# Moving the state-space products of layer 0 behind the last score maximum, with their PSUM bank lent to the maxima

## The chip, the cores and the metric

The kernel runs on the 8 cores of one Trainium2 chip, each core working on its own sequence of the batch with all the weights, and no core talks to another. The metric is the device time of the slowest core in microseconds (us). Each core has TensorE (PE, and PEld for its weight loads), VectorE (DVE), ScalarE (ACT), GpSimd (POOL) and SyncE (SP); PE writes into eight PSUM banks of 128x512 fp32, which only DVE and ACT read.

## The reference, cut to what matters

```python
xn = layernorm(x)
# state-space branch of layer 0
u, res = split(xn @ in_proj.T)
uc = conv(u) + conv_b
delta = softplus(uc @ dt_proj.T + dt_b)
gu = uc * sigmoid(delta)
state = 0.9 * state + 0.1 * gu[t]          # for each t of 512
s = states @ out_proj.T + res
# attention and experts of layer 0
x1 = layernorm(xn + mha(xn))               # 16 heads of 8, 512 tokens
moe = sum(comb[e] * (relu(x1 @ w1[e] + b1[e]) @ w2[e] + b2[e]) for e in range(8))
x = x + s * silu(layernorm(x1 + moe))
# layer 1: linear attention times silu of 15 experts and a shared unit, on layernorm(x)
```

## The kernel before, in words

All of it is one program, written out by hand. Each engine has a loop over the same **slots** `s` in `range(END)`, and tables at the top of the file say at which slot a step is issued. Within an engine the order is the slots' order, with the steps of one slot in the order of the loop's body; the engines meet only through semaphores. So a PE step that waits holds up everything behind it on PE.

**Attention.** The work is cut into 8 groups `n` (2 halves of the sequence by 4 groups of heads), with 8 items in each. At slot `s` below 64 `maxima(s)` on PE makes one 128x512 block of scores (L446), from which DVE takes the negated row maximum (L945, `nm`). PE turns the two-piece shift of a group (`shift`, L419 with `pad`), DVE adds it to the queries (L952), POOL spreads them over head strips (L1327, `qx`), and 16 slots after the maxima `scores(j)` makes the block again, transposed and shifted (L464); ACT takes its exponential (L764, `probs`). `weighted` (L476) multiplies probabilities and values: it stands in the table twice at slot 8n+21 and twice at 8n+25, so that four slots separate one pair from the next. ACT copies the result of a group (L893, `oT`), PE turns it back (L419 with `oT`), and DVE divides (L974, L977).

Maxima use banks 0 and 1 in turn: `maxima(i)` waits until DVE has read item i-2 (`s_read`). Scores use banks 2 and 3 in turn and wait for ACT in the same way. Bank 4 holds the weighted sums, 6 and 7 the small things. **Bank 5** (`ps_a`) is used one after the other by the key stacks of the first slots, by the state-space products, and then by the first four expert products.

**State-space branch** (`ssm_at`, one copy on each engine). PE makes z0 and z1, the step sizes of the two channel halves, in two 128x128x512 fp32 products each (L487, L489), p in two (L494, L496), res in one (L499), and turns the sum (L419 with `tap`, four blocks). Between them ACT takes two tanh (L772), DVE makes `gu` (L959), scans p (L964) and adds res (L967), and ACT copies the turned sum to `s_tok` (L788). `AT` gives their slots; `SECOND` is how many slots the second product of a pair comes after the first.

**Experts of layer 0.** Expert k of a half is `expert_up` (L553, four matmul records), relu on ACT (L814, `hz`), `expert_down` (L566, eight records, three slots after the up, `DOWN0`) and the weighted add on DVE (L1051). `MOE0` gives the slots of the ups of each half. The first four ups go to bank 5 so that they can run while scores still hold banks 2 and 3 (`EARLY`). In the same slots `post_at` does the projection, layer norm and gate of each half, and `SPLIT1` casts the weights of layer 1 on ACT and DVE (L900, L904, L1258).

**Behind them.** `TAIL0` and `GATE1` start the second layer norm and the gate of layer 1 relative to `MOE0`; then come the 34 units of layer 1 (L663 to L665, L678).

Of the kernel before, what the change touches and what calls it, by code (L numbers as in the profile page):

```python
# [14 lines left out]
ALU = mybir.AluOpType  # L15
ACT = mybir.ActivationFunctionType
AX = mybir.AxisListType.X
# [21 lines left out]
NI = H * NG  # L39
ITEMS = 8  # L40
# [3 lines left out]

EARLY = 4
WARM = [8, 1, 1]
ATT_END = ITEMS * NI + LAG + 6
MOE0 = [[ATT_END + o for o in (-14, -12, -10, -5, -2, 0, 3, 6)],  # L50
        [ATT_END + o for o in (11, 13, 16, 17, 19, 20, 22, 25)]]
UNITS = E1 + 2
FFN1 = [MOE0[1][-1] + 2, MOE0[1][-1] + 2 + 2 * UNITS]
END = FFN1[1] + 2 * UNITS + 16

AT = {"k1": 0, "q1": 1, "bo": 3, "k2": 5, "q2": 7, "k3": 11, "q3": 15, "conv": 7, "tables": 22, "z0": 29, "z1": 36, "p": 44,
      "res": 52, "s_turn": 58}
TAP = 3
SECOND = 4
SHIFT, OUTPUT = 10, LAG + 10  # L60
WEIGHTED = [LAG + 5, LAG + 5, LAG + 9, LAG + 9]
POST_AT = {"onT": 0, "on_sb": 1, "proj": 2, "r1": 2, "rstd1": 4, "z": 5, "turn2": 6, "x1": 7, "logits": 8, "group": 9,
# [53 lines left out]
def gc_uses():  # L116

    at = [(0, "bo")]
    for n in range(NI):
        at += [(ITEMS * n + SHIFT, f"shift{n}"), (ITEMS * n + OUTPUT + 1, f"ot{n}")]  # L120
    for h in range(H):
        at.append((GATE1[h] + GATE1_AT["cturn1"], f"cT1_{h}"))
        at.append((LIN_END + LIN2_AT["oT"] + 2 * h, f"loT_{h}"))
        at.append((GATE1[h] + GATE1_AT["bias1"], f"bias1_{h}"))
    return [n for _, n in sorted(at)]


VEC = [("bq", NG), ("bk", NG), ("mbq", NG), ("mbk", NG), ("mq", 1), ("mk", 1), ("conv_w", 8), ("conv_b", 2), ("dt_b", 2),
# [19 lines left out]
def build(nc, d, out):  # L148
    with ExitStack() as ctx:
# [227 lines left out]

        def ps_z(k):

            return ps_a if k < EARLY else ps_t[k % 2]  # L380

        def expert_of(u):

# [31 lines left out]
        def _(pe):  # L415
# [15 lines left out]
            def maxima(i):  # L431

                n, t, r = i // ITEMS, i % ITEMS // 4, i % 4
                h, g = n // NG, n % NG
                if i % ITEMS == 0 and h == 0:
                    pe.wait_ge(ga.read, ga.full(f"k{g}"))
                    pe.wait_ge(gb.read, gb.full(f"q{g}"))
                if i >= 2:
                    pe.wait_ge(s_read, i - 1)
                if n == 0:  # L440
                    q, k = qs[32 * r:32 * r + KS, g, t * P:(t + 1) * P], ks[32 * r:32 * r + KS, g, :]
                else:

                    pe.wait_ge(qm_made, n)
                    q, k = qm[:, n % 2, r, t * P:(t + 1) * P], ks[:, g, :]
                pe.matmul(ps_m[i % 2][:], q, k, start=True, stop=True).then_inc(s_made, 1)  # L446

            def shift(n):

# [30 lines left out]
            def ssm_at(s):  # L480
                for i in range(2):
                    if s == AT[f"z{i}"]:
                        if i == 0:
                            pe.wait_ge(conv_add, 6)
                            pe.wait_ge(w_ssm, 16 * 2)
                        pe.wait_ge(ga.read, ga.start(f"z{i}"))
                        pe.matmul(ps_a[:], w_dt[:, 0, i * P:(i + 1) * P], uc[:, 0, :], start=True, stop=False)  # L487
                    if s == AT[f"z{i}"] + SECOND:
                        pe.matmul(ps_a[:], w_dt[:, 1, i * P:(i + 1) * P], uc[:, 1, :], start=False, stop=True).then_inc(ga.made, 1)  # L489
# [48 lines left out]
            def expert_up(h, e):  # L538
# [3 lines left out]
                    pe.wait_ge(gb.read, gb.full(f"turn2_{h}"))  # L542
                if k == 0:
                    pe.wait_ge(w_moe0, 16 * 2)
                    pe.wait_ge(ga.read, ga.full("s_turn"))
                if k == EARLY:
                    pe.wait_ge(exp_done, ITEMS * NI)
                if 1 <= k < EARLY:
                    pe.wait_ge(z_sb, 2 * k)
                if k >= EARLY + 2:  # L550
                    pe.wait_ge(z_sb, 2 * (k - 1))
                for c in range(2):
                    mm = pe.matmul(ps_z(k)[:, SH * c:SH * (c + 1)], w1[:, e, c * P:(c + 1) * P], x1T[:, h, :], start=True, stop=True)  # L553
# [364 lines left out]
        def _(dve):  # L918
# [23 lines left out]
            def maximum(i):  # L942
                n, t, r = i // ITEMS, i % ITEMS // 4, i % 4
                dve.wait_ge(s_made, i + 1)
                v.tensor_reduce(nm[:, n % 2, t, r:r + 1], ps_m[i % 2][:], AX, ALU.max, negate=True).then_inc(s_read, 1)  # L945

            def shift_rows(n):
                h, g = n // NG, n % NG
# [553 lines left out]
```

## Time and profile before

| | |
|---|---|
| time, median of 3 runs | 195.57 us (195.47 to 195.7) |
| the profiled execution | 195.7 us |
| its span on the slowest core (core 0) | 193.9 us |
| spans of the 8 cores | 190.6 to 193.9 us |
| busy: PE, PEld, DVE, ACT, POOL | 90%, 65%, 71%, 50%, 34% |
| chain that ended last: PE, DVE, issue, ACT | 77%, 9%, 5%, 5% |

The profile is of core 0. Its rows give the start of a piece in us, its length, the engine, the line of the kernel, the operation with output and inputs, how many instructions it has, and in brackets how long the engine was idle ahead of it and what ended that. Matmul records of one engine overlap, so the time that a piece takes on PE is read from its start to the start of the next one. An fp32 product shows as two records and a score block as one.

### The profile page before, as it was taken

What the parts mean: (1) busy time and instruction counts of PE and PEld (TensorE: products, weight loads), DVE (VectorE), ACT (ScalarE), POOL (GpSimd) and SP (SyncE); (2) the same over time, 40 slices, a digit from 0 to 9 for tenths busy, and PEclk for the clock granted to TensorE, in tenths of its full rate; (3) what the DMA queues carried; (4) which work ended last, traced back from release to release, by engine and by line L of the source; (5) the groups of instructions that cost most, each with busy time, mean ns of one, the idle gap of its engine ahead of it and who ended that gap; (6) DMA issues with size and microseconds to landing.
All of it is one profiled execution on the core that took longest, in us unless ns stands there. A gap on an engine that the chain in (4) does not pass through costs nothing.

```text
span 193.9 us, 3440 instructions; the slowest of 8 cores (190.6 to 193.9 us)
## 1 busy us (share of the span) xinstructions
PE 173.7 (90%) x1120; PEld 126.4 (65%) x1120; DVE 136.8 (71%) x398; ACT 97.2 (50%) x203; POOL 66.2 (34%) x85
## 2 busy tenths in 40 slices
PE   7998987989898989997997978999898999899980
PEld 6652343535454555554774967899787999799970
DVE  2226889786676778865134588865789879988884
ACT  2164447764556545667866554544632442434320
POOL 5300469999575763544000051110021360000000
PEclk9999669999999999999999699999999999999997
DMA  5999970000000000000000000000000000000000
GB/s 95 271 357 286 365 265 0 3 2 3 0 0 3 0 0 3 0 0 0 3 2 0 3 2 0 0 0 3 0 0 5 0 0 3 0 27 5 2 0 27
DMA packets 4175, 8.42 MB, mean 43 GB/s; under 512 B 807, under 2 KB 3006, under 8 KB 3774
## 3 DMA queue, kind: packets, MB, share of 16 engines
q1 hardware_dynamic: 3598, 7.75, 12.6%
q10 hardware_dynamic: 560, 0.46, 1.1%
q8 instruction: 9, 0.15, 0.3%
q14 instruction: 8, 0.07, 0.1%
HBM read 7.94 MB, written 0.26 MB: 42 GB/s over the span
## 4 chain that ended last, share of the span: by engine, by line
PE 77%; DVE 9%; issue 5%; ACT 5%; POOL 2%; POOLq 0%; ACTq 0%; DVEq 0%
PE bank L464 8%; PE bank L476 8%; PE bank L678 7%; PE bank L446 7%; PE bank L566 7%; PE bank L553 6%; PE bank L429 4%; PE bank L419 4%; PE bank L424 4%; PE bank L663 4%; PE bank L665 4%; PE bank L664 4%; DVE nm L945 2%; POOL uc L1341 1%; DVE acc L1197 1%
## 5 line engine op out<-in xcount | busy, mean ns | idle before, releaser
L945 DVE TENSOR_REDUCE nm<-bank 128x1 f32<-128x512 f32 x64 | 42.7, 686 | 16.6 <-PE bank L446 16.5
L764 ACT ACTIVATE probs<-bank 128x512 f32<-128x512 f32 x64 | 37.1, 599 | 25.9 <-PE bank L464 25.7
L464 PE MATMUL bank<-qx,ks 128*128 128x512 f32 x64 | 32.3, 510 | 1.2 <-ACT probs L764 0.8
L855 ACT ACTIVATE gel<-bank,vec 128x256 f32<-128x256 f32 x34 | 16.0, 474 | 28.1 <-PE bank L665 27.3
L446 PE MATMUL bank<-ks,qm 128*128 128x512 f32 x56 | 25.1, 455 | 1.3 <-DVE nm L945 1.2
L678 PE MATMUL bank<-fc,a 128*128 128x128 f32 x120 | 18.9, 280 | 1.6 <-DVE acc L1197 1.4
L1280 POOL TENSOR_SCALAR rstd<-mv 128x2 f32<-128x2 f32 x8 | 1.8, 226 | 53.4 <-DVE mv L927 53.4
L1327 POOL TENSOR_TENSOR qx<-qs,vec 128x512 fp32r<-128x512 f32 x16 | 17.2, 1093 | 8.3 <-DVE qs L952 8.3
L464 PEld LDWEIGHTS bank<-qx,ks 128*128 128x128 f32 x64 | 12.0, 188 | 11.4 <-issue 9.7
L566 PE MATMUL bank<-w,hz 128*128 128x128 f32 x128 | 18.0, 286 | 1.2 <-ACT hz L814 1.2
L1179 DVE SCALAR_TENSOR_TENSOR a<-bank,vec,gel 128x256 f32<-128x256 f32 x34 | 16.3, 480 | 3.9 <-issue 2.1
L566 PEld LDWEIGHTS bank<-w,hz 128*128 128x128 f32 x128 | 17.2, 200 | 2.6 <-ACT hz L814 2.0
L1197 DVE SCALAR_TENSOR_TENSOR acc<-bank,comb,acc 128x128 f32<-128x128 f32 x60 | 18.0, 343 | 0.3 <-PE bank L678 0.2
L814 ACT ACTIVATE hz<-bank,vec 128x256 f32<-128x256 f32 x32 | 13.3, 470 | 9.3 <-PE bank L553 6.0
L678 PEld LDWEIGHTS bank<-fc,a 128*128 128x128 f32 x120 | 15.9, 191 | 2.6 <-issue 1.6
L553 PE MATMUL bank<-x1T,w 128*128 128x256 f32 x64 | 17.3, 397 | 0.0
L1303 POOL TENSOR_TENSOR qm<-qs,vec 128x1024 fp32r<-128x1024 f32 x7 | 13.3, 1897 | 11.6 <-DVE qs L939 11.6
L476 PE MATMUL bank<-probs,v_aug 128*32 128x256 f32 x256 | 17.1, 385 | 0.0
L446 PEld LDWEIGHTS bank<-ks,qm 128*128 128x128 f32 x56 | 11.1, 199 | 8.7 <-DVE nm L945 4.3
L1051 DVE SCALAR_TENSOR_TENSOR acc<-bank,comb,acc 128x128 f32<-128x128 f32 x32 | 9.7, 344 | 10.0 <-PE bank L566 9.8
L553 PEld LDWEIGHTS bank<-x1T,w 128*128 128x128 f32 x64 | 11.6, 196 | 1.4
L476 PEld LDWEIGHTS bank<-probs,v_aug 128*32 128x32 f32 x256 | 6.6, 109 | 7.8 <-issue 3.5
(208 smaller groups left out, 330.8 us busy)
## 6 DMA issues: line engine op xcount, KB each, us to landing
w<-in_w SPq DMA_DIRECT2D x2, 1024.0 KB, 9.7
fc<-in_fc SPq DMA_DIRECT2D x1, 1920.0 KB, 15.3
fc<-in_fc SPq DMA_DIRECT2D x1, 960.0 KB, 17.7
rows<-in_rows SPq DMA_DIRECT2D x1, 512.0 KB
w_k<-in_w_k SPq DMA_DIRECT2D x1, 256.0 KB, 4.5
w_q<-in_w_q ACTq DMA_DIRECT2D x1, 256.0 KB, 6.6
w_dt<-in_w_dt SPq DMA_DIRECT2D x1, 256.0 KB, 5.6
sfc<-in_sfc SPq DMA_DIRECT2D x1, 256.0 KB, 9.9
```

Source lines behind the costliest of these rows:

```text
L446: pe.matmul(ps_m[i % 2][:], q, k, start=True, stop=True).then_inc(s_made, 1)
L464: pe.matmul(ps_t[j % 2][:], ks[:, g, kt * P:(kt + 1) * P], qx[:, n % 2, 2 * rp:2 * rp + 2, :], start=True, stop=True).then_inc(t_made, 1)
L476: mm = pe.matmul(ps_o[32 * r:32 * r + 32, 0:SH], v_aug[:, kt, 4 * g + r, :], probs[:, 2 * kt + r // 2, r % 2 * SH:(r % 2 + 1) * SH], start ...
L553: mm = pe.matmul(ps_z(k)[:, SH * c:SH * (c + 1)], w1[:, e, c * P:(c + 1) * P], x1T[:, h, :], start=True, stop=True)
L566: mm = pe.matmul(ps_y[k % 2][:, t * P:(t + 1) * P], hz[:, k % 2, c, t * P:(t + 1) * P], w2[:, e, c, :], start=(c == 0), stop=(c == 1))
L678: mm = pe.matmul(ps_y[k % 2][:, t * P:(t + 1) * P], a1[:, k % RING, t * P:(t + 1) * P], w, start=True, stop=True)
L764: a.activation(probs[:, j % ITEMS, :], ps_t[j % 2][:], ACT.Exp, scale=SCALE).then_inc(exp_done, 1)
L855: a.activation(gel[:, k % RING, :], ps_g[k % RING][:, 0:SH], ACT.Gelu, bias=bias).then_inc(gelu_done, 1)
L945: v.tensor_reduce(nm[:, n % 2, t, r:r + 1], ps_m[i % 2][:], AX, ALU.max, negate=True).then_inc(s_read, 1)
L1179: v.scalar_tensor_tensor(out=a1[:, k % RING, :], in0=ps_g[k % RING][:, SH:S], scalar=bias, in1=gel[:, k % RING, :], op0=ALU.add, op1=ALU.m ...
L1197: ins = v.scalar_tensor_tensor(out=sums, in0=ps_y[k % 2][:, t * P:(t + 1) * P], scalar=1.0 if u < 2 else comb1[:, TH * h + t, u - 2:u - 1] ...
L1327: p.tensor_tensor(qx[:, n % 2, 2 * rp:2 * rp + 2, :], q, one.unsqueeze(2).broadcast_to([P, 2, SH]), ALU.mult).then_inc(qx_made, 1)
```

## The change

The state-space steps move from slots 29 to 58 to slots 65 to 77, behind the last maximum (slot 63), and `SECOND` goes from 4 to 1, so that the two products of a pair are one slot apart. z0 now waits for the last maximum to be read. Bank 5 is free between the last key stack and slot 65, and from item 16 on it is the third bank of the maxima: banks 0, 1 and 5 in turn, each `maxima(i)` waiting for the last item that used its bank. The expert ups of the first half move from slots 72, 74, 76, 81, 84, 86, 89 and 92 to every second slot from 81 to 95; none goes to bank 5 any more, all use banks 2 and 3, and all wait for the last exponential. `TAIL0[0]` and `GATE1[0]`, which are relative to the last of these slots, move by three. The slots of the second half and of layer 1 stay.

```diff
--- before.py
+++ after.py
@@ -44,19 +44,18 @@
 
 
 
-EARLY = 4
 WARM = [8, 1, 1]
 ATT_END = ITEMS * NI + LAG + 6
-MOE0 = [[ATT_END + o for o in (-14, -12, -10, -5, -2, 0, 3, 6)],
+MOE0 = [[ATT_END + o for o in (-5, -3, -1, 1, 3, 5, 7, 9)],
         [ATT_END + o for o in (11, 13, 16, 17, 19, 20, 22, 25)]]
 UNITS = E1 + 2
 FFN1 = [MOE0[1][-1] + 2, MOE0[1][-1] + 2 + 2 * UNITS]
 END = FFN1[1] + 2 * UNITS + 16
 
-AT = {"k1": 0, "q1": 1, "bo": 3, "k2": 5, "q2": 7, "k3": 11, "q3": 15, "conv": 7, "tables": 22, "z0": 29, "z1": 36, "p": 44,
-      "res": 52, "s_turn": 58}
+AT = {"k1": 0, "q1": 1, "bo": 3, "k2": 5, "q2": 7, "k3": 11, "q3": 15, "conv": 7, "tables": 22, "z0": 65, "z1": 68, "p": 72,
+      "res": 75, "s_turn": 77}
 TAP = 3
-SECOND = 4
+SECOND = 1
 SHIFT, OUTPUT = 10, LAG + 10
 WEIGHTED = [LAG + 5, LAG + 5, LAG + 9, LAG + 9]
 POST_AT = {"onT": 0, "on_sb": 1, "proj": 2, "r1": 2, "rstd1": 4, "z": 5, "turn2": 6, "x1": 7, "logits": 8, "group": 9,
@@ -123,6 +122,16 @@
         at.append((LIN_END + LIN2_AT["oT"] + 2 * h, f"loT_{h}"))
         at.append((GATE1[h] + GATE1_AT["bias1"], f"bias1_{h}"))
     return [n for _, n in sorted(at)]
+
+
+def max_bank(i):
+
+    return i % 2 if i < 16 else (0, 1, 5)[(i - 16) % 3]
+
+
+def last_max(b, end):
+
+    return max((i for i in range(end) if max_bank(i) == b), default=None)
 
 
 VEC = [("bq", NG), ("bk", NG), ("mbq", NG), ("mbk", NG), ("mq", 1), ("mk", 1), ("conv_w", 8), ("conv_b", 2), ("dt_b", 2),
@@ -377,7 +386,7 @@
 
         def ps_z(k):
 
-            return ps_a if k < EARLY else ps_t[k % 2]
+            return ps_t[k % 2]
 
         def expert_of(u):
 
@@ -435,15 +444,18 @@
                 if i % ITEMS == 0 and h == 0:
                     pe.wait_ge(ga.read, ga.full(f"k{g}"))
                     pe.wait_ge(gb.read, gb.full(f"q{g}"))
-                if i >= 2:
-                    pe.wait_ge(s_read, i - 1)
+                was = last_max(max_bank(i), i)
+                if was is not None:
+                    pe.wait_ge(s_read, was + 1)
+                elif max_bank(i) == 5:
+                    pe.wait_ge(ga.read, ga.full("k3"))
                 if n == 0:
                     q, k = qs[32 * r:32 * r + KS, g, t * P:(t + 1) * P], ks[32 * r:32 * r + KS, g, :]
                 else:
 
                     pe.wait_ge(qm_made, n)
                     q, k = qm[:, n % 2, r, t * P:(t + 1) * P], ks[:, g, :]
-                pe.matmul(ps_m[i % 2][:], q, k, start=True, stop=True).then_inc(s_made, 1)
+                pe.matmul(bank[max_bank(i)][:], q, k, start=True, stop=True).then_inc(s_made, 1)
 
             def shift(n):
 
@@ -483,6 +495,7 @@
                         if i == 0:
                             pe.wait_ge(conv_add, 6)
                             pe.wait_ge(w_ssm, 16 * 2)
+                            pe.wait_ge(s_read, ITEMS * NI)
                         pe.wait_ge(ga.read, ga.start(f"z{i}"))
                         pe.matmul(ps_a[:], w_dt[:, 0, i * P:(i + 1) * P], uc[:, 0, :], start=True, stop=False)
                     if s == AT[f"z{i}"] + SECOND:
@@ -542,12 +555,8 @@
                     pe.wait_ge(gb.read, gb.full(f"turn2_{h}"))
                 if k == 0:
                     pe.wait_ge(w_moe0, 16 * 2)
-                    pe.wait_ge(ga.read, ga.full("s_turn"))
-                if k == EARLY:
                     pe.wait_ge(exp_done, ITEMS * NI)
-                if 1 <= k < EARLY:
-                    pe.wait_ge(z_sb, 2 * k)
-                if k >= EARLY + 2:
+                if k >= 2:
                     pe.wait_ge(z_sb, 2 * (k - 1))
                 for c in range(2):
                     mm = pe.matmul(ps_z(k)[:, SH * c:SH * (c + 1)], w1[:, e, c * P:(c + 1) * P], x1T[:, h, :], start=True, stop=True)
@@ -942,7 +951,7 @@
             def maximum(i):
                 n, t, r = i // ITEMS, i % ITEMS // 4, i % 4
                 dve.wait_ge(s_made, i + 1)
-                v.tensor_reduce(nm[:, n % 2, t, r:r + 1], ps_m[i % 2][:], AX, ALU.max, negate=True).then_inc(s_read, 1)
+                v.tensor_reduce(nm[:, n % 2, t, r:r + 1], bank[max_bank(i)][:], AX, ALU.max, negate=True).then_inc(s_read, 1)
 
             def shift_rows(n):
                 h, g = n // NG, n % NG
```

PE in the middle of attention, around the first state-space product: L464 makes scores, L446 maxima, L476 weighted sums, L487 the first product of z0. Before:

```order
59 L476 MATMUL bank<-probs,v_aug 32x256 x8
60 L487 MATMUL bank<-uc,w_dt 128x512
61 L464 MATMUL bank<-qx,ks 128x512
62 L446 MATMUL bank<-ks,qm 128x512
```

and after (L476, L458 and L488 are now the lines of scores, maxima and weighted sums):

```order
59 L488 MATMUL bank<-probs,v_aug 32x256 x8
60 L476 MATMUL bank<-qx,ks 128x512
61 L458 MATMUL bank<-ks,qm 128x512
62 L476 MATMUL bank<-qx,ks 128x512
```

The product is gone from between weighted sum and score, and so are the six others further on.

PE from slot 69 to slot 77, behind the last maximum. Before, with expert ups (L553) and downs (L566):

```order
163 L476 MATMUL bank<-probs,v_aug 32x256 x8
164 L464 MATMUL bank<-qx,ks 128x512 x3
165 L553 MATMUL bank<-x1T,w 128x256 x2
166 L464 MATMUL bank<-qx,ks 128x512
167 L476 MATMUL bank<-probs,v_aug 32x256 x8
168 L464 MATMUL bank<-qx,ks 128x512
169 L553 MATMUL bank<-x1T,w 128x256 x2
170 L464 MATMUL bank<-qx,ks 128x512
171 L419 MATMUL bank<-ident,oT 128x128 x2
172 L566 MATMUL bank<-w,hz 128x128 x4
```

and after, with z1's second product (L502), p (L507, L509), res (L512) and the turn (L428 with `tap`):

```order
160 L502 MATMUL bank<-uc,w_dt 128x512
161 L476 MATMUL bank<-qx,ks 128x512 x3
162 L507 MATMUL bank<-th,w_out 128x512
163 L476 MATMUL bank<-qx,ks 128x512
164 L488 MATMUL bank<-probs,v_aug 32x256 x8
165 L509 MATMUL bank<-th,w_out 128x512
166 L476 MATMUL bank<-qx,ks 128x512 x2
167 L512 MATMUL bank<-xT,w_in 128x512
168 L428 MATMUL bank<-ident,oT 128x128 x2
169 L476 MATMUL bank<-qx,ks 128x512 x2
170 L488 MATMUL bank<-probs,v_aug 32x256 x8
171 L428 MATMUL bank<-ident,tap 128x128 x4
```

The products stand where three ups and three downs stood, one to three scores apart.

ACT at the end of attention. Before:

```order
55 L764 ACTIVATE probs<-bank 128x512 x2
56 L900 CAST stack_a<-sfc 128x512
57 L764 ACTIVATE probs<-bank 128x512
58 L806 COPY cT<-bank 8x256
59 L904 CAST qs<-fc 128x512
60 L814 ACTIVATE hz<-bank,vec 128x256 x2
61 L893 COPY oT<-bank 128x256
```

and after:

```order
49 L773 ACTIVATE probs<-bank 128x512 x4
50 L797 COPY s_tok<-bank 128x512
51 L909 CAST stack_a<-sfc 128x512
52 L773 ACTIVATE probs<-bank 128x512
53 L815 COPY cT<-bank 8x256
54 L913 CAST qs<-fc 128x512
55 L823 ACTIVATE hz<-bank,vec 128x256 x2
56 L902 COPY oT<-bank 128x256
```

The copy of the turned sum now stands ahead of the last exponential, beside the cast that stood there already.

## Rows read from the trace of the kernel before

**Rows 1.** The page: the granted clock of PE in 40 slices of 4.85 us.

```profile
PEclk9999669999999999999999699999999999999997
```

**Rows 2.** Windows, core 0: stretch, length, busy PE, PEld, DVE, ACT, POOL, clock.

```profile
36.39:44.80 8.41, 7.48 (x54) 3.89 (x53) 6.03 (x12) 5.72 (x12) 8.16 (x9) 1.00 0.01 2
44.80:73.97 29.17, 27.23 (x172) 14.35 (x171) 20.92 (x39) 15.62 (x31) 20.96 (x26) 1.00 0.01 1
...
85.60:101.92 16.32, 15.28 (x128) 10.12 (x127) 5.43 (x24) 11.89 (x27) 2.31 (x4) 1.00 0.01 2
```

**Rows 3.** Timeline of PE, slots 21 to 29, no state-space product: start, length, and so on.

```profile
40.18 0.49 PE L446 MATMUL bank<-ks,qm 128*128 128x512 f32 x1 [0.27 <-DVE nm L945]
40.60 1.07 PE L476 MATMUL bank<-probs,v_aug 128*32 128x256 f32 x16
...
43.53 0.41 PE L419 MATMUL bank<-ident,oT 128*128 128x128 f32 x2 [0.52 <-DVE qs L952]
```

**Rows 4.** Timeline of DVE: the table step, `gu` twice, the scan.

```profile
38.76 0.57 DVE L1245 TENSOR_SCALAR vec<-vec 128x2 f32<-128x2 f32 x1
...
53.36 1.15 DVE L959 SCALAR_TENSOR_TENSOR th<-th,uc 128x512 f32<-128x512 f32 x1
...
62.23 0.69 DVE L959 SCALAR_TENSOR_TENSOR th<-th,uc 128x512 f32<-128x512 f32 x1
...
69.56 1.21 DVE L964 TENSOR_TENSOR_SCAN scan<-decay,bank 128x512 f32<-128x512 f32 x1
```

**Rows 5.** Timeline of PE, slots 33 to 41, with z0's second product and both of z1.

```profile
49.20 1.07 PE L476 MATMUL bank<-probs,v_aug 128*32 128x256 f32 x16
...
55.25 1.07 PE L476 MATMUL bank<-probs,v_aug 128*32 128x256 f32 x16
...
59.52 0.85 PE L476 MATMUL bank<-probs,v_aug 128*32 128x256 f32 x12
```

**Rows 6.** Chain that ended last: start, length, what; two of the seven products.

```profile
45.87 1.06 PE bank L487 x2
...
58.26 0.86 PE bank L489 x2
```

**Rows 7.** Timeline of PE behind slot 69: a wait in it, and waits behind it.

```profile
91.71 0.47 PE L464 MATMUL bank<-qx,ks 128*128 128x512 f32 x1 [0.54 <-ACT probs L764]
...
105.88 0.44 PE L419 MATMUL bank<-ident,oT 128*128 128x128 f32 x2 [1.19 <-ACT oT L893]
...
115.13 0.44 PE L419 MATMUL bank<-ident,z 128*128 128x128 f32 x2 [1.22 <-DVE z L932]
...
121.56 1.16 PE L566 MATMUL bank<-w,hz 128*128 128x128 f32 x8 [1.17 <-ACT hz L814]
```

**Rows 8.** Timeline of PE: wait for the gate of layer 1.

```profile
140.82 0.39 PE L595 MATMUL bank<-ident,comb 128*15 128x128 f32 x2 [1.19 <-DVE comb L1142]
```

**Rows 9.** Chain that ended last: an expert up and a down.

```profile
94.71 0.86 PE bank L553 x4
96.09 0.89 PE bank L566 x8
```

**Rows 10.** Timeline of ACT: exponential, tanh, the copy, the cast.

```profile
51.59 0.60 ACT L764 ACTIVATE probs<-bank 128x512 f32<-128x512 f32 x1 [2.05 <-PE bank L464]
52.09 0.68 ACT L772 ACTIVATE th<-bank,vec 128x512 f32<-128x512 f32 x1
...
81.13 0.58 ACT L788 COPY s_tok<-bank 128x512 f32<-128x512 f32 x1
...
101.17 0.61 ACT L900 CAST stack_a<-sfc 128x512 fp32r<-128x512 f32 x1
```

**Rows 11.** Windows from the last turn of attention to the end of expert_down 8: core 0, core 3.

```profile
105.88:122.56 16.68, 14.29 (x87) 12.87 (x88) 12.19 (x46) 9.37 (x23) 4.28 (x6) 0.90 0.01 1
...
107.34:122.35 15.01, 12.63 (x87) 11.45 (x88) 12.11 (x46) 9.36 (x23) 4.27 (x6) 1.00 0.01 2
```

**Rows 12.** Cores: span and mean granted clock, one of the eight.

```profile
core 3: 193.7 us, clock 0.976
```

## The prediction

> **What bounds the kernel now.** I first read the granted clock [rows 1], then windows [rows 2], then the timeline of PE from one pair of weighted sums to the next, because four slots always lie between pairs and the stretches compare. Slots 21 to 29, without a state-space product, took 8.41 us [rows 2]. The four of them with the turns of a group took 8.41 - 4.21 = 4.20; in them PE waits 0.52 for the turn of `oT`, which has to wait for DVE's add to the queries [rows 3]. The other four took 40.60 - 36.39 = 4.21, but with DVE's table step of 0.57 in the way and PE waiting 0.27 for a maximum [rows 3, 4]. The like stretch of slots 37 to 41 has one product in it: 59.52 - 55.25 = 4.27, and without its 0.86 it is 3.41 [rows 5, 6]. Between them lies a stretch with turns and two products of 1.05 and 0.86: it took 55.25 - 49.20 = 6.05, and 6.05 - 1.91 = 4.14, close to the clean 4.20 [rows 5, 6]. So in the middle of attention every product lies on the path with its full length, though DVE has 20.9 and ACT 15.6 us of work in 29.2 [rows 2]. PE is bound there by its own order, with waits for exponentials and for `oT`, and hardly for maxima.
>
> From slot 65 on no maximum is made and PE has room: 16.32 us for 16 slots, with three expert ups and three downs in it [rows 2]. In and behind it PE waits 0.54, 1.19, 1.22 and 1.17 us, each time for a chain over ACT and DVE [rows 7], and 1.19 at the gate of layer 1 [rows 8]. PE has the same work in both kernels, so the end moves by what its waits, and its clock, change.
>
> **The change, part by part.** All terms are against the profiled execution, 195.7 us (its span of 193.9 and 1.8 around it); it lies 0.13 above the median of the runs.
>
> *Products out of the middle.* Two at 1.06 and five at 0.86 [rows 6] give 2.12 + 4.30 = 6.4 us, all on the path by the sums above: **-6.4**. The turn of `tap` in slot 58 stood where PE would have waited for `oT` in any case (rows 3 have that wait without it), so its going is costed at nothing there. The tanh, `gu`, scan and add that leave ACT and DVE ran beside PE's work. What could keep the middle long is POOL: 20.96 us of work in three groups [rows 2], which after the change have 3 x (3.41 + 4.20) = 22.8 us. That fits, with 1.8 to spare.
>
> *The third bank.* It helps where PE waits for a maximum. That is the stretch with the table step: 4.21 against 3.41, **-0.8**. Elsewhere PE's wait for the exponential comes first, and I cost the bank at nothing there. Bounds 0 (the exponentials hold that stretch as long) and -0.8; I take -0.8 because the 3.41 was measured with the same exponentials and two banks.
> The gap of 0.52 at the turn, which comes back in every group, ends with a DVE add to the queries [rows 3], and no bank shortens that. The Trainium skill, Perfetto Trace Analysis, Optimization Strategy, says that the same gap repeating on the engine that ought to be full can be a sign of too little PSUM for the next tile. By that the third bank would close this gap too, which is a rival below.
>
> *Slots 65 to 83.* From weighted sum 65 to the last turn of `oT` it took 105.88 - 85.60 = 20.3 us [rows 2, 7]. Work that comes in: seven products at 0.86 and the turn of `tap`, taken like half a product since it has half as many columns to stream, 6.4 us. Work that goes out: three ups at 0.86 and three downs at 0.89 [rows 9], 5.3. So **+1.1** of work. The new waits come from the steps being only one to three slots apart:
> z1 waits until the first tanh has read bank 5; the tanh stands on ACT behind two exponentials and the `oT` copy. About 0.5 us of that is uncovered.
> p waits for the second tanh and `gu`: from the score of slot 70 it is 0.45 to the start of its exponential, 0.5 for it, 0.6 for the tanh, 0.7 for `gu` (1.15 in the other row), 0.1 to PE, so 2.35 [rows 4, 10], against 0.85 of scores on PE: 1.5.
> res waits for the scan: 0.2 + 1.1 + 0.1 behind p, less two scores of 0.23: 0.9 [rows 4].
> The last weighted sum waits for the last exponential, ahead of which ACT now has the `s_tok` copy (0.5 net of overlap) and the cast (0.55) in a row [rows 10]; before, only the cast was there, and an expert down covered it: 1.2.
> Together 4.1, less the 0.54 of before [rows 7]: **+3.6**. Bounds +1.2, where ACT runs ahead and half of each is hidden, and +4.8, where `gu` takes 1.15 and nothing else overlaps.
>
> *Expert halves put off.* Three ups and downs more stand behind slot 81: 3 x 1.75 = 5.25 us. They come ahead of the turn of z (wait 1.22) and of the expert down that waited for `hz` (1.17) [rows 7], and fill both: -2.4. New: the projection waits for the `o_nT` copy, which on ACT now stands behind the relu of a later up, 0.4, and the gate logits likewise 0.2. Sum **+3.5**, bounds +2.9 (no new wait) and +5.25 (both old waits come back, as their chains too are set off later).
>
> *Gate of layer 1.* It starts three slots later, with fewer expert adds between its small DVE steps but also less work of PE ahead of its turn. I cost it at **0**; bounds -1.2, the whole wait [rows 8], and +2.
>
> *The clock.* On core 0 the granted clock falls to one half (1.2 GHz) in one slice, behind the wait that ends at 105.88, and is full before it [rows 1, 7]. Core 3 does the same steps at clock 1.00 in 15.01 us instead of 16.68 [rows 11]: such a fall costs 1.7. Core 3 ends only 0.2 us ahead [rows 12], as it lost time earlier. In slots 72 to 83 PE will wait more than it does anywhere behind 44 us now, so a core like core 3 may get the fall too. Bounds 0 and 3.4 (two falls); I take **+0.5**, as only some cores would get it newly and a part of it would lie over waits.
> In the middle, where PE pauses in every group, the clock stays full [rows 2]. The Trainium skill, TensorE: Matmul & The Clock Gate, A second HAM failure mode: psum-queue depth-cycling, tells of a kernel whose clock went down and up because PE kept pausing between groups while it cycled through banks. The rows here do not show that, and by that rule three falls more, 5 us, would come from the three groups that lose their products.
>
> Sum: -6.4 - 0.8 + 1.1 + 3.6 + 3.5 + 0 + 0.5 = +1.5, on the median **197.1 us**.
>
> **The rivals.**
> *The waits hide (faster).* ACT and DVE have only 11.9 and 5.4 us of work in the 16.3 [rows 2], so tanh and scan may run while PE has scores and weighted sums. If the new waits come to 1.2, the experts to 2.9 and no core gets a new fall, the sum is -6.4 - 0.8 + 1.1 + 1.2 + 2.9 = -2.0: 193.6. It decides once the new waits stay under 2.2 us with the experts as summed. Against it: ACT takes its steps strictly in order, exponentials between them. Chance 0.28.
> *The bubble is the bank (faster).* If the gap of 0.5 at each turn goes in five groups: +1.5 - 2.5 = -1.0, 194.6. Against it: what ends the gap. Chance 0.05.
> *Nothing moves.* The terms cancel, at new waits of about 2.4 us: 195.6. Chance 0.10.
> *The clock falls more.* One whole fall on every core gives 1.7 in place of 0.5, 198.3; two give 200.0. Against: with pauses of a fifth of the time in the middle it never fell. Chance 0.15.
> *The gate is late.* The gate of layer 1 holds PE 2 us longer: 199.1. Chance 0.07.
> *The forecast* has 0.35, with 196.0 to 198.2 as its own range.
>
> **How the numbers follow.** A measurement of this kernel tells 0.2%, about 0.4 us, from no change. Faster: 0.28 + 0.05 = 0.33. Same: 0.10. Slower: 0.35 + 0.15 + 0.07 = 0.57. The range starts at 193.5, which takes in most of the first rival, and ends at 199.2, which leaves out the two falls.
>
> **What would show it.** In the middle: pairs of weighted sums 3.4 and 4.2 us apart from slot 21 to 61, and that of slot 65 at about 78.4 instead of 85.60. In the tail: p waiting for `gu`, res for the scan, the last weighted sum for the last exponential, each about 1 us, and the last turn of `oT` near 103. In the experts: no wait above 0.5 us from there to expert_down 8. It is wrong if the middle keeps its stretches of 5 to 6 us, if slots 65 to 83 take under 22 us, or if the low clock and not PE's waits makes the difference.

## The result and the profile after

| | before | after |
|---|---|---|
| time, beside each other on one chip | 195.52 us | 199.44 us |
| ratio, with its 95% interval | | 1.0202 [1.0181, 1.0223] |
| the profiled execution | 195.7 us | 199.29 us |
| its slowest span | 193.9 us (core 0) | 197.5 us (core 6) |
| spans of the 8 cores | 190.6 to 193.9 us | 193.7 to 197.5 us |

(In some executions of any of these kernels the cores of one die are slower at a lower clock; the ratios leave such executions out and the medians count them, and without its one the change took 199.28, 199.29 and 199.60.)

The change makes the kernel 2.0% slower, 3.9 us. The forecast was 197.1, +1.5. The direction held, but the time lies 0.2 us above the end of the range.

First the granted clock of the slowest core of after, core 6, in 40 slices of 4.94 us:

```profile
PEclk9999698799999999999985999999999999999999
```

Slices 21 and 22 (98.8 to 108.6 us) stand at 8 and 5. In before only one slice had fallen there, to 6 [rows 1]. Two of the cores of after (span and mean granted clock):

```profile
core 4: 193.7 us, clock 0.979
...
core 6: 197.5 us, clock 0.965
```

Behind 95 us cores 1, 5, 6 and 7 have one stretch of low clock of 6.8 us (101.8 to 108.6 on core 6), cores 2 and 3 one of 3.4 us, cores 0 and 4 none. I call this the late fall, or the late low clock. So there are two questions: what happened on a core where the clock stayed full, and what the clock added on the slowest.

**The core without a fall.** Windows of core 4 after: start and end, length, then busy PE, PEld, DVE, ACT, POOL, clock. They run from weighted sum 65 to the last turn of `oT`, on to the end of expert_down 8, on to the turn for the gate of layer 1, and to the end.

```profile
77.75:102.89 25.14, 19.99 (x133) 9.54 (x132) 8.99 (x25) 13.38 (x30) 2.31 (x4) 1.00 0.00 1
102.89:122.59 19.70, 18.16 (x122) 16.65 (x123) 13.79 (x51) 11.76 (x29) 3.10 (x4) 1.00 0.00 1
122.59:142.49 19.90, 18.73 (x133) 17.06 (x130) 14.69 (x63) 10.47 (x25) 2.81 (x6) 1.00 0.00 1
142.49:193.70 51.21, 45.01 (x360) 42.73 (x360) 43.41 (x151) 17.83 (x41) 6.04 (x3) 0.99 0.02 7
```

| stretch | before | after | moved | forecast |
|---|---|---|---|---|
| start to weighted sum 21 (core 0 before, core 4 after) | 36.39 [rows 2] | 35.68 | -0.7, see below | 0 |
| to weighted sum 65 | 49.21 [rows 2] | 42.07 | -7.14 | -7.2 |
| to the last turn of `oT` | 20.28 [rows 2, 7] | 25.14 | +4.86 | +4.7 |
| to the end of expert_down 8, at full clock | 15.01 [rows 11] | 19.70 | +4.69 | +3.5 |
| from there to the end | 71.3 | 71.1 | -0.2 | 0 |
| sum at full clock, from weighted sum 21 on | | | +2.2 | +1.0 |

(The 71.3 is 193.9 - 122.56 of the profile and of [rows 11].) The first line is no part of the change. The cores of one execution reach weighted sum 21 at different times, 34.88 to 37.47 us in before and 35.68 to 36.71 in after. All have some low clock by then: core 1 of before, the first to get there, 3.5 us of it, core 0 7.0. The first pair of weighted sums on core 4 and core 6 of after and on core 3 of before:

```profile
35.68 1.07 PE L488 MATMUL bank<-probs,v_aug 128*32 128x256 f32 x16
...
36.71 1.15 PE L488 MATMUL bank<-probs,v_aug 128*32 128x256 f32 x16
...
37.47 0.89 PE L476 MATMUL bank<-probs,v_aug 128*32 128x256 f32 x12
```

So at full clock the change costs 2.2 us where the sum had 1.0. In the middle of attention the pairs of weighted sums stand as forecast, 3.40 and 4.21 us apart. Timeline of PE on core 6:

```profile
44.47 1.07 PE L488 MATMUL bank<-probs,v_aug 128*32 128x256 f32 x16
...
47.87 1.07 PE L488 MATMUL bank<-probs,v_aug 128*32 128x256 f32 x16
...
50.81 0.41 PE L428 MATMUL bank<-ident,oT 128*128 128x128 f32 x2 [0.52 <-DVE qs L961]
...
52.08 1.07 PE L488 MATMUL bank<-probs,v_aug 128*32 128x256 f32 x16
...
78.85 1.07 PE L488 MATMUL bank<-probs,v_aug 128*32 128x256 f32 x16
...
84.23 1.12 PE L500 MATMUL bank<-uc,w_dt 128*128 128x512 f32 x2 [0.25 <-ACT th L781]
...
88.66 0.47 PE L476 MATMUL bank<-qx,ks 128*128 128x512 f32 x1 [0.54 <-ACT probs L773]
...
89.87 1.12 PE L507 MATMUL bank<-th,w_out 128*128 128x512 f32 x2 [0.74 <-DVE th L968]
...
94.65 1.13 PE L512 MATMUL bank<-xT,w_in 128*128 128x512 f32 x2 [0.90 <-DVE scan L973]
...
100.47 0.64 PE L488 MATMUL bank<-probs,v_aug 128*32 128x256 f32 x8 [1.16 <-ACT probs L773]
...
104.86 0.69 PE L428 MATMUL bank<-ident,oT 128*128 128x128 f32 x2 [1.19 <-ACT oT L902]
...
111.13 0.71 PE L526 MATMUL bank<-w_o,o_nT 128*128 128x128 f32 x4 [0.30 <-ACT o_nT L803]
...
116.09 0.44 PE L428 MATMUL bank<-ident,z 128*128 128x128 f32 x2 [0.74 <-DVE z L941]
...
118.78 0.61 PE L536 MATMUL bank<-w_gate,x1T 128*128 128x12 f32 x4 [0.50 <-ACT x1T L806]
```

The wait of 0.52 at the turn is as it was before [rows 3]. From 84 us on stand the four new waits (0.25, 0.74, 0.90, 1.16), each ended by the engine that was forecast (tanh, `gu`, scan, last exponential); and behind 104.86 three waits that before did not have (0.30, 0.74 where before had 1.22, 0.50) [rows 7].

**The slowest core.** The same two stretches on core 6:

```profile
78.85:104.86 26.01, 20.86 (x134) 9.96 (x133) 8.98 (x25) 13.39 (x30) 2.31 (x4) 0.94 0.00 1
104.86:126.36 21.50, 19.97 (x123) 18.19 (x123) 13.79 (x51) 11.75 (x29) 3.10 (x4) 0.91 0.00 1
```

and the granted clock (the column behind POOL) where it falls:

```profile
97.00:100.50 3.50, 2.34 (x32) 1.07 (x21) 0.65 (x2) 2.54 (x6) 0.00 (x0) 1.00 0.00 0
100.50:104.00 3.50, 3.17 (x16) 1.73 (x16) 0.83 (x2) 0.95 (x3) 0.00 (x0) 0.68 0.00 0
104.00:107.50 3.50, 2.64 (x9) 2.28 (x10) 1.37 (x4) 1.53 (x5) 0.00 (x0) 0.50 0.01 2
107.50:111.00 3.50, 3.33 (x21) 3.04 (x20) 1.21 (x3) 2.16 (x7) 0.00 (x0) 0.84 0.00 0
```

The clock is full through the waits of 0.74, 0.90 and 1.16, goes to its lower level (1.2 GHz) behind them, stays there over the wait of 1.19, and comes back near 108.6. Cores 2 and 3, with 3.4 us of it, fall only behind the wait of 1.19. The two stretches are 26.01 - 25.14 = 0.87 and 21.50 - 19.70 = 1.80 longer than on core 4: the low clock costs this core 2.7 us. Its other 1.1 us to core 4 were lost early (1.0 of it before weighted sum 21, 36.71 against 35.68). Before, no core had both: core 0 had the late fall and core 3 the early loss [rows 11, 12]. So core 6 comes out of core 3: 193.7, +2.2 for the structure, +2.7 for the clock, and -1.2 because core 3 was 0.8 later at weighted sum 21 (37.47 against 36.71) and took 0.4 longer from there to 65 than core 0 did. That gives 197.4, and 197.5 was measured.

### The profile page after: what moved, and what is told of

It is laid out like the page before. It is cut to its first block, busy times and chain, and to the rows that moved or that the text cites. A ratio compares the mean times of both kernels' runs of the same rounds, so it can differ in the third digit from the quotient of the medians.

```text
span 197.5 us, 3440 instructions; the slowest of 8 cores (193.7 to 197.5 us)
## 1 busy us (share of the span) xinstructions
PE 174.8 (88%) x1120; PEld 126.3 (64%) x1120; DVE 136.6 (69%) x398; ACT 97.1 (49%) x203; POOL 65.1 (33%) x85
## 4 chain that ended last, share of the span: by engine, by line
PE 69%; DVE 14%; issue 7%; POOL 5%; ACT 4%; DVEq 0%; POOLq 0%; ACTq 0%
PE bank L488 7%; PE bank L476 7%; PE bank L562 7%; PE bank L458 6%; PE bank L687 6%; PE bank L575 5%; PE bank L428 4%; PE bank L438 4%; PE bank L433 4%; PE bank L672 3%; PE bank L674 3%; PE bank L673 3%; DVE nm L954 2%; DVE acc L1206 2%; POOL uc L1350 2%
## 5 line engine op out<-in xcount | busy, mean ns | idle before, releaser
L476 PE MATMUL bank<-qx,ks 128*128 128x512 f32 x64 | 31.0, 493 | 1.2 <-ACT probs L773 0.8
L458 PE MATMUL bank<-ks,qm 128*128 128x512 f32 x56 | 24.0, 432 | 1.3 <-DVE nm L954 1.1
L823 ACT ACTIVATE hz<-bank,vec 128x256 f32<-128x256 f32 x32 | 13.4, 471 | 17.1 <-PE bank L562 13.6
L476 PEld LDWEIGHTS bank<-qx,ks 128*128 128x128 f32 x64 | 12.4, 194 | 11.5 <-issue 9.1
L562 PE MATMUL bank<-x1T,w 128*128 128x256 f32 x64 | 18.5, 416 | 0.0
L488 PE MATMUL bank<-probs,v_aug 128*32 128x256 f32 x256 | 17.4, 387 | 1.2 <-ACT probs L773 1.2
L1336 POOL TENSOR_TENSOR qx<-qs,vec 128x512 fp32r<-128x512 f32 x16 | 16.3, 1042 | 6.4 <-DVE qs L961 6.4
L575 PE MATMUL bank<-w,hz 128*128 128x128 f32 x128 | 17.5, 283 | 0.0
L458 PEld LDWEIGHTS bank<-ks,qm 128*128 128x128 f32 x56 | 11.1, 199 | 5.6 <-DVE nm L954 3.7
L488 PEld LDWEIGHTS bank<-probs,v_aug 128*32 128x32 f32 x256 | 6.6, 110 | 10.5 <-ACT probs L773 5.2
```

What stands on the lines that cost most here:

```text
L458: pe.matmul(bank[max_bank(i)][:], q, k, start=True, stop=True).then_inc(s_made, 1)
L476: pe.matmul(ps_t[j % 2][:], ks[:, g, kt * P:(kt + 1) * P], qx[:, n % 2, 2 * rp:2 * rp + 2, :], start=True, stop=True).then_inc(t_made, 1)
L488: mm = pe.matmul(ps_o[32 * r:32 * r + 32, 0:SH], v_aug[:, kt, 4 * g + r, :], probs[:, 2 * kt + r // 2, r % 2 * SH:(r % 2 + 1) * SH], start ...
L575: mm = pe.matmul(ps_y[k % 2][:, t * P:(t + 1) * P], hz[:, k % 2, c, t * P:(t + 1) * P], w2[:, e, c, :], start=(c == 0), stop=(c == 1))
L1336: p.tensor_tensor(qx[:, n % 2, 2 * rp:2 * rp + 2, :], q, one.unsqueeze(2).broadcast_to([P, 2, SH]), ALU.mult).then_inc(qx_made, 1)
```

## The experiments

Two theories stand against each other. By the one the loss is PE's new waits and the later experts, at full clock. By the other, half of it or more is the clock that falls behind these waits. Beside them the runs ask whether the third bank and each part of the schedule is worth what the windows say. All ratios are to before, run beside each kernel.

### Two banks for the maxima

```diff
 def max_bank(i):
-    return i % 2 if i < 16 else (0, 1, 5)[(i - 16) % 3]
+    return i % 2
```

> The changed kernel, with the maxima on banks 0 and 1 in turn all through. Theory (the bank serves the one stretch with the table step): 0.8 us more than the changed kernel's 199.4, so 200.2, and every other pair of weighted sums 3.4 and 4.2 us apart as before. Rival (the bank shortens the whole middle): the stretches of 3.4 and 4.2 grow too and the time is 202 or more.

Measured: 200.5 us, 1.1 above the change; the rival's 202 is refuted. Timeline of PE, core 0:

```profile
36.36 1.07 PE L488 MATMUL bank<-probs,v_aug 128*32 128x256 f32 x16
...
40.15 0.49 PE L458 MATMUL bank<-ks,qm 128*128 128x512 f32 x1 [0.28 <-DVE nm L954]
40.57 1.07 PE L488 MATMUL bank<-probs,v_aug 128*32 128x256 f32 x16
...
43.50 0.41 PE L428 MATMUL bank<-ident,oT 128*128 128x128 f32 x2 [0.52 <-DVE qs L961]
44.76 1.07 PE L488 MATMUL bank<-probs,v_aug 128*32 128x256 f32 x16
...
48.31 1.07 PE L488 MATMUL bank<-probs,v_aug 128*32 128x256 f32 x16
...
79.62 1.07 PE L488 MATMUL bank<-probs,v_aug 128*32 128x256 f32 x16
```

The wait for a maximum is back (0.28), and its stretch with it: 40.57 - 36.36 = 4.21. The next one without turns takes 3.55 where three banks give 3.40, so the bank also saves 0.15 in each of the next three such stretches, which the forecast had at nothing. From weighted sum 21 to 65 it is 79.62 - 36.36 = 43.26 with two banks, 42.07 to 42.14 with three and 49.21 in before: without the third bank the products' leaving gives 6.0, and the bank gives the other 1.2. The wait of 0.52 at the turn is the same with two banks and with three.

### Products of no use in PE's waits

Two more fp32 products of 256 columns are put in four places: ahead of p, ahead of res, ahead of the second half of the last weighted sum, and ahead of the last turn of `oT`. Their results are used nowhere.

```diff
+            def fill(n):
+
+                for _ in range(n):
+                    pe.matmul(bank[0][:, 0:SH], w_in0[:, 0:P], xT[:, 0:SH], start=True, stop=True)
...
                 if s == AT["p"]:
+                    fill(2)
                     pe.wait_ge(ssm_gu, 2)
```

> The changed kernel, with two extra 128x128x256 fp32 products (0.86 us together) into idle bank 0 at each of four waits of PE: ahead of p, of res, of the second half of the last weighted sum, and of the last turn of oT. Their result is not used. Theory (the low clock behind slot 81 comes from PE's waits there): the second low stretch goes on all cores, the cores that had 6.8 us of it (1, 5, 6, 7) end 2.3 us earlier, the steps themselves at most 0.3 later: 197.4. Rival (the low clock has another cause): it stays, and the time is 199.4 to 199.8.

Measured: 196.91 us, 1.0065 [1.0042, 1.0088], 2.5 us faster than the change with more work on PE; the theory had 197.4, and the rival is refuted. On core 0 the stretch from weighted sum 65 to the last turn is the 25.14 of core 4 after:

```profile
78.81 1.07 PE L493 MATMUL bank<-probs,v_aug 128*32 128x256 f32 x16
...
103.95 0.44 PE L428 MATMUL bank<-ident,oT 128*128 128x128 f32 x2 [0.33 <-ACT oT L913]
```

and the clock of the whole middle and tail is full (windows, core 0):

```profile
40.00:180.00 140.00, 131.34 (x951) 99.38 (x950) 101.23 (x320) 73.65 (x163) 43.69 (x56) 1.00 0.01 2
```

No core has a low clock between 40 and 180 us, and the spans are 193.2 to 194.8. The waits' ends did not move, only what PE did in them. So the low clock is shown as a cause of its own, worth 2.5 us to the changed kernel. It isn't 2.5 of the 3.9, as before pays for a late fall too: with products of no use it takes 194.71 (below). Between the two versions without any late fall lie 196.91 - 194.71 = 2.2 us (2.0 by the ratios), which is the 2.2 of the table. The clock is the other 1.7 to 1.9.

### The experts put off, the products left in the middle

In before, `MOE0[0]` as in the change and no expert in bank 5.

```diff
-EARLY = 4
+EARLY = 0
...
-MOE0 = [[ATT_END + o for o in (-14, -12, -10, -5, -2, 0, 3, 6)],
+MOE0 = [[ATT_END + o for o in (-5, -3, -1, 1, 3, 5, 7, 9)],
```

> The kernel before, with only the slots of the first half's experts (and EARLY = 0, all ups in banks 2 and 3) taken from the change; products stay in the middle. Theory (the two moves cost each other: it is the waits between the products that cost, and the experts put off lose only what they do not fill): slots 65 to 81 get about 5 us shorter and the stretch behind them 4.7 longer, at most one more low clock stretch: 195.2 to 196.9. Rival (putting off the experts is the loss by itself): 199 or more.

Measured: 196.31 us, 1.005 [1.0028, 1.0072], inside the theory's range and far from the rival's 199. Timeline of PE, core 0:

```profile
85.50 1.07 PE L476 MATMUL bank<-probs,v_aug 128*32 128x256 f32 x16
...
102.60 0.44 PE L419 MATMUL bank<-ident,oT 128*128 128x128 f32 x2 [1.19 <-ACT oT L893]
...
107.07 0.71 PE L513 MATMUL bank<-w_o,o_nT 128*128 128x128 f32 x4 [0.30 <-ACT o_nT L794]
...
112.03 0.44 PE L419 MATMUL bank<-ident,z 128*128 128x128 f32 x2 [0.74 <-DVE z L932]
...
114.72 0.61 PE L523 MATMUL bank<-w_gate,x1T 128*128 128x12 f32 x4 [0.49 <-ACT x1T L797]
```

The stretch to the last turn is 17.1 instead of 20.3, 3.2 shorter and not 5, and behind the turn stand the three waits of the change, 0.30, 0.74 and 0.49. They come from the experts' slots, not from the products. Late low clock there is none on any core, though waits of 0.54, 0.72, 0.67 and 1.19 follow one another in the same stretch. At full clock the part costs -3.2 + 4.7 = 1.5 us (196.31 against the 194.71 of before without its late fall is 1.6), and the time only 0.7 to 1.0, since the late low clock of before is gone with it. Why waits that large do not bring it here isn't shown.

### The last exponential ahead of the copy and the cast

In the change, the `s_tok` copy two slots later and the casts of `SPLIT1` two slots later.

```diff
-SPLIT1 = [ATT_END - 8 + 2 * i
+SPLIT1 = [ATT_END - 6 + 2 * i
...
-                if s == AT["s_turn"] + 1:
+                if s == AT["s_turn"] + 3:
```

> The changed kernel, with the copy of the turned sum and all casts of layer 1's weights two slots later on ACT, so that none stands ahead of the last exponential. Theory: the wait of 1.16 before the last weighted sum goes, and the last turn of oT comes 1.1 earlier: 198.3, or 197.3 if the low clock gets shorter on the slow cores too. Rival (the casts then hold up relu or the units of layer 1): 199.4 or more.

Measured: 198.31 us, 1.0131 [1.0082, 1.0179], as the theory had it. Timeline of PE, core 3:

```profile
98.56 0.64 PE L488 MATMUL bank<-probs,v_aug 128*32 128x256 f32 x8 [0.15 <-ACT probs L773]
```

The wait goes from 1.16 to 0.15, the stretch from 25.14 to 24.27 (102.22 - 77.95), and the late low clock stands on three cores, for 3.4 us each, where the change had it on six. The 1.1 in time is more than the 0.9 of the stretch; how the rest divides isn't told by one comparison.

### Three experts back in slots 71 to 79

On top of the last one, ups 0 to 2 in slots 71, 74 and 79 in bank 0, their downs in bank 1, the others from slot 81 on.

```diff
-MOE0 = [[ATT_END + o for o in (-5, -3, -1, 1, 3, 5, 7, 9)],
+EARLY = 3
+MOE0 = [[ATT_END + o for o in (-15, -12, -7, -5, -2, 0, 3, 6)],
...
-            return ps_t[k % 2]
+            return bank[0] if k < EARLY else ps_t[k % 2]
```

> The changed kernel with the order on ACT of the run before (copy and casts behind the last exponential), and with three expert halves back among the state-space products: ups 0 to 2 in slots 71, 74 and 79 in bank 0, their downs in 74, 77 and 82 in bank 1, both banks free since the last maximum; the later experts and what hangs on them in the slots of the kernel before. Theory (the move costs by what PE waits between the products and by 4.7 us of experts pushed behind): the 7.8 us of the middle stay won, slots 65 to 83 take about 26.5 us instead of 20.3, and from there on it is the kernel before, with no low clock in between: -1.6, 193.9. Rival (the products behind the last maximum cost whatever stands beside them, since ACT's and DVE's chain sets the pace there): slots 65 to 83 take over 28 us and the time is 195.6 or more.

Measured: 195.84 us, 1.0027 [1.0002, 1.0051], 1.9 above what was expected. That is the rival's time (195.6 or more), but not its reason, which was a stretch of over 28 us. Timeline of PE, core 0:

```profile
78.30 1.07 PE L493 MATMUL bank<-probs,v_aug 128*32 128x256 f32 x16
...
105.14 0.44 PE L433 MATMUL bank<-ident,oT 128*128 128x128 f32 x2 [0.30 <-ACT oT L913]
...
107.00 1.13 PE L586 MATMUL bank<-w,hz 128*128 128x128 f32 x8 [0.55 <-ACT hz L834]
...
120.22 1.16 PE L586 MATMUL bank<-w,hz 128*128 128x128 f32 x8 [1.44 <-ACT hz L834]
```

The stretch came out as worked out (26.84 against 26.5) and no core has the late low clock. What was missed is twofold. The middle gives 7.1 us and not 7.8. And behind the turn waits for `hz` of 0.55 and 1.44 are new or longer [rows 7]: from the turn to the end it is 193.1 - 105.14 = 88.0 us, where core 3 of before, also without a late fall, had 193.7 - 107.34 = 86.4 [rows 11, 12]. Together -7.1 + 6.6 + 1.6 = 1.1 above the 194.7 that before takes without its late fall (below), and that is the 195.8. In the profiled execution, 196.86 of 195.0 to 197.1, the slowest core is one that lost time early: core 5 ends at 195.1 with a clock of 0.76 from 20 to 40 us, core 0 at 193.1 with 0.87:

```profile
20.00:40.00 20.00, 17.35 (x54) 7.52 (x54) 14.85 (x25) 10.88 (x18) 15.44 (x16) 0.76 0.50 168
```

### The same, at other slots

Ups 0 to 2 in slots 70, 73 and 76 instead of 71, 74 and 79.

```diff
-MOE0 = [[ATT_END + o for o in (-15, -12, -7, -5, -2, 0, 3, 6)],
+MOE0 = [[ATT_END + o for o in (-16, -13, -10, -5, -2, 0, 3, 6)],
```

> As the run with early ups in bank 0, with ups 0 to 2 in slots 70, 73 and 76 (downs 73, 76, 79) instead of 71, 74 and 79. Theory: the same work in the same stretch, other waits filled; within 1 us of that run, later rather than earlier, as the last exponential has nothing in front of it to fill: 193.9 to 194.9. Rival (the place of an up beside p and res decides): off by more than 1 us.

Measured: 197.17 us, 1.0106 [1.0066, 1.0147], 1.3 above the one before it; the rival held. The stretch to the last turn is 28.7 us in place of 26.8, with waits of 1.44 for the scan and 1.19 at the turn, from there to the end it is 1.0 shorter, and three cores have a late low clock of 3.4 us again. Which wait an up fills matters as much as that it is there.

### Products of no use, in the kernel before

In before, one pair of them ahead of its last turn of `oT`, in bank 2.

```diff
                     if s == ITEMS * n + OUTPUT + 1:
+                        if n == NI - 1:
+                            pe.wait_ge(exp_done, ITEMS * NI)
+                            fill(2)
                         pe.wait_ge(ot_made, n + 1)
```

> The kernel before, with two extra 128x128x256 fp32 products into the idle bank 2 ahead of the last turn of oT, where PE waits 1.19. Theory (the fill only helps where the low clock follows): the low stretch at 106 us goes on cores 0 and 4, but cores without it already end as late, so 195.2 to 195.6. Rival (every kernel of this kind gains from a fill by 2 us, so the run with fills said nothing about the change): 194.0 or less.

Measured: 194.71 us, 0.9965 [0.9939, 0.999], between the two theories' numbers. The late low clock is gone from all cores and the spans are 191.3 to 192.9. The wait of 1.19 [rows 7] is 0.33 with the products in it:

```profile
105.28 0.44 PE L419 MATMUL bank<-ident,oT 128*128 128x128 f32 x2 [0.33 <-ACT oT L901]
```

So before itself paid about 0.8 us for the clock. Its own executions beside the last two sets of runs say the same: in ten of them no core had a mean clock under 0.97, as cores 0 and 4 with the late fall have it, and nine of these took 194.06 to 194.99 us and one 195.55; all others took 195.34 us or more.

### The copy of the normed heads ahead of a relu

In the change, the experts' ups at slots 81, 83, 86, 88, 90, 92, 94 and 95.

```diff
-MOE0 = [[ATT_END + o for o in (-5, -3, -1, 1, 3, 5, 7, 9)],
+MOE0 = [[ATT_END + o for o in (-5, -3, 0, 2, 4, 6, 8, 9)],
```

> The changed kernel, with the first half's ups from the third on one slot later (81, 83, 86, 88, 90, 92, 94, 95), so that on ACT the copies of the second half's o_nT and x1T stand ahead of the relu of the up beside them and not behind it. Theory (of the 4.7 us that the experts put off cost, 1.5 are three waits for these copies and the chain that they start): the waits of 0.30 and 0.50 go and that of 0.74 for z stays about as it is, 0.8 less: 198.6. Rival (the experts' own work is all of it): no change, 199.2 to 199.6.

Measured: 197.92 us, 1.0126 [1.0089, 1.0162], 0.7 better than expected. Timeline of PE, core 0:

```profile
102.98 0.44 PE L428 MATMUL bank<-ident,oT 128*128 128x128 f32 x2 [1.19 <-ACT oT L902]
...
111.32 0.44 PE L428 MATMUL bank<-ident,z 128*128 128x128 f32 x2 [1.10 <-DVE z L941]
```

The waits for `o_nT` and `x1T` are gone and that for `z` is 1.10 instead of 0.74, a net 0.44 less. The time fell by 1.5. On cores without a late fall it is 192.8 - 102.98 = 89.8 us from the last turn to the end, where the change has 193.7 - 102.89 = 90.8. So 1.0 of it is work and waits at full clock, more than the three rows account for; the rest isn't told apart.

### Both, and both with products of no use

The edits of the last exponential and of the last section together; then the same with pairs of unused products ahead of p, of res and of the last turn.

> The run before together with the order on ACT that puts copy and casts behind the last exponential. Theory: the two waits add up, 1.1 and 0.8 less than the changed kernel: 197.5. Rival (what one frees, the other fills): 198.3 or more.

> The run before with the extra products ahead of p, res and the last turn of oT (none ahead of the last weighted sum, where there is no wait left). Theory (what remains above the kernel before is the low clock behind slot 81): no low stretch between 40 and 180 us on any core, and 195.0 to 196.2, about level with the kernel before. Rival (the waits decide and not the clock): as without the fill, 197 or more.

Measured: 196.44 us, 1.0032 [1.0006, 1.0057], 1.1 better than the theory, and 194.71 us, 0.9979 [0.9947, 1.0012], 0.3 below its range; both rivals are refuted. Slowest core of the first, in the profiled execution (197.24 us, the slowest of the eight behind the ratio):

```profile
core 1: 195.5 us, clock 0.959
```

Core 1 alone has the late low clock (3.4 us), and it is also the one that lost most early (it took 43.27 us from weighted sum 21 to 65, the others 42.0 to 42.2); it sets the time. With the products of no use no core has it, the spans are 191.8 to 192.9, and the time is level with before, and the same as before gets from its own pair (194.71 in both). Of all versions here none beats that of before with its one pair of unused products, the only one whose interval lies below 1.

## Why the prediction was right and wrong, point by point

**Products out of the middle, -6.4, and the third bank, -0.8: right in sum, by two errors that cancel.** Together -7.1 for -7.2. With two banks the products' leaving gave 6.0, as the stretch of slots 37 to 41 goes to 3.55 without its product and not to the 3.41 that was read from it. The bank gives 1.2 and not 0.8, as it also takes three such stretches from 3.55 to 3.40, where the exponential was thought to come first.

**Bubble at the turn: the rival is refuted.** The wait stays 0.52 with three banks and with two, and DVE's add to the queries ends it each time. The reading of the Trainium skill, Perfetto Trace Analysis, Optimization Strategy, that a repeating gap can mean too little PSUM does not fit this gap (0.52 with either number of banks); the measurement decides.

**Slots 65 to 83, +4.7: right in sum (+4.9), by two errors that cancel.** The waits rose by less than forecast. On core 4 they are 0.37 + 0.25 + 0.54 + 0.74 + 0.90 + 1.16 + 1.19 = 5.15; before they were 0.49 at the `oT` turn of slot 67, and 0.54 and 1.19 [rows 7], 2.22. That is +2.9, not +3.6: p waits 0.74 and not 1.5, and the 0.54 stayed. The work rose by more, +1.9 and not +1.1. The chain that ended last on core 4 shows why (start, length, what):

```profile
78.82 1.05 PE bank L500 x2
...
80.56 0.86 PE bank L502 x2
...
83.14 1.12 PE bank L500 x2
...
85.50 1.06 PE bank L502 x2
```

A pair of 512-column fp32 products costs 0.86 where it stands behind scores, and 1.05 to 1.12 where it stands behind a weighted sum or a wait. In the new places six of the seven are of the dear kind, 7.4 us together; the sum took all seven at 0.86, which is 6.0.

**Experts put off, +3.5: mis-sized, +4.7.** The work was right: three ups and three downs, 5.25 forecast, 18.16 - 12.63 = 5.5 measured as busy time ([rows 11] for before). The waits were not. This is a step that failed, by 1.2 us. Of the 2.4 that was to be filled, 0.74 stayed at `z`, since the chain to `z` starts later too, and the copies of `o_nT` and `x1T`, which now stand behind relus on ACT, cost 0.30 and 0.50. The run with only the experts moved shows the same three waits. The bounds of this term (2.9 to 5.25) held it.

**Gate of layer 1, 0: right.** The rest of the program is 0.2 shorter. The wait at the gate is 0.67 in place of 1.19 [rows 8]:

```profile
146.25 0.39 PE L604 MATMUL bank<-ident,comb 128*15 128x128 f32 x2 [0.67 <-DVE comb L1151]
```

**The clock, +0.5: mis-sized, +1.7 to 1.9.** This is the other step that failed, again by some 1.2 us. The low clock takes 2.7 us on the slowest core, and filling the waits gives back 2.5; before paid 0.8 for its own late fall, so the difference is 1.7. The mechanism, its place and its bounds (0 to 3.4) were in the forecast, and so was the rival "the clock falls more", whose one whole fall (1.7) is what came; the value was not. It was taken small because only some cores were thought to get a fall newly, and because the low clock was thought to lie partly over waits. But the time is that of the slowest of eight cores. Six of them fell, four for twice as long, and in all three executions (199.28, 199.29, 199.60) the slowest core had a mean clock of 0.965. In the profiled one these are cores 1, 5 and 6, which have the long fall and also reached weighted sum 21 last (36.58 to 36.71); whether the two belong together no run shows.
The forecast was 2.4 us short: 1.2 for the experts, 1.2 for the clock, 0.2 for slots 65 to 83, less 0.2 for the rest of the program. With either of the first two right the time would have come out inside the range.
The argument against the rival misread its row. It says that PE pauses a fifth of the time in the middle and the clock never falls. In the middle PE is busy 27.23 of 29.17 us [rows 2], so it pauses for 7% of it, in after for 8% (31.78 of 34.38 us on core 6, clock 1.00). A fifth is what the change made of the tail: on core 6 PE is busy 20.86 of 26.01 us from weighted sum 65 to the last turn. In the middle waits of 0.5 stand 7.6 us apart; in the tail those of 0.74, 0.90 and 1.16 come within 11 us ahead of the fall, and that of 1.19 in it. Nor was the clock of core 0 full all the way to 105.88, as the forecast has it: it was low in slices 5 and 6, 19 to 29 us [rows 1], and the early loss goes with that. The Trainium skill, TensorE: Matmul & The Clock Gate, A second HAM failure mode: psum-queue depth-cycling, describes falls from repeated small pauses; the middle disagrees with it (clock 1.00), while the tail looks like it.

**The other rivals.** "The waits hide" needed new waits under 2.2 us and found 2.9, besides 1.9 of work. "The gate is late" did not happen.

**What stays open.** Where the clock of a core falls before 45 us and for how long (3.5, 7 or some 10 us), which differs between cores and executions; it was there before the change and sets the time wherever the late fall is gone. Also why waits of 1.19 in a row with three smaller ones cost clock on no core when only the experts were moved, and on two cores in before. Each core of one program gives its own answer, and no run here separates what decides.

## What to carry to other kernels

A wait on PE has two prices, its length and the clock behind it, and the second can be the larger: price a move that gathers waits of about 1 us in one place by the core that has the fall and the early loss together, not by the mean core. Compare stretches from the same step to the same step: from the start of the program the middle seemed to give 7.8 us, from weighted sum 21 it gives 7.1. A step that moves brings its chain along, so ask for each copy on ACT what now stands ahead of it, and for each wait that is to be filled whether its own chain has moved too. When a product has no other place than a gap, read its price from rows with the same neighbour; and where a gap can't be closed, a product whose result nobody uses may be worth its place.

## What the runs showed of the hardware that was not expected

Two unused 256-column fp32 products in each of four waits made the program 2.5 us faster (199.44 to 196.91), and one such pair made the kernel before 0.35% faster (0.9965 [0.9939, 0.999]). The fall of the clock differs between the cores of one execution of one program: none, 3.4 or 6.8 us of low clock behind the same rows. A pair of fp32 products of 512 columns costs 0.86, 1.05 or 1.12 us by what stands ahead of it.
